# Five stages of the token order in both slot tables, and the output sums moved earlier, of a top-4 expert layer on one Trainium2 core

### What does this kernel compute?

```
x = x + attention(layernorm(x))        # touches the first 16 tokens of each sequence only
x = x + ffn(layernorm(x))              # 8 x 512 tokens of 256 numbers
ffn:  topk_idx, topk_w = route(tokens)             # 4 of 32 experts for each token
      hidden = silu(t @ gate_w[e].T) * (t @ up_w[e].T)     # 128 wide
      mixed  = sum over the 4 chosen e of topk_w * (hidden @ down_w[e].T)
      out    = mixed + shared_experts(tokens)
```

### What does the change do?

Both tables go by five stages of the token order (up to token tile 8, 16, 20, 24 and all), so that all pairs of tiles 1 to 8 are done by step 63, then 95, 111 and 127. The early table counts two stages, the late one five. PE gives the counts by stage with two small products more (L939 to L943 of before). 20 token tiles are summed in the loop, in ten pairs that start at the steps of `SUM_AT` and take four steps each; SP issues both loads of a pair behind `load_tile(SUM_AT + 6)`. Four more tiles (q = 20 to 23) go through the five early buffers too: they are loaded once the scatters of 127 steps have landed, and DVE sums them right behind the loop. The last eight are loaded and summed as the last 14 were. The first group of 8 tiles is stored in SP's loop, at step 110 of it, the next (9 to 16, 17 to 20) behind it.

```diff
-OUT_GROUPS = [(1, 9), (9, 17), (17, 19), (0, 1), (19, 25), (25, 28), (28, 30), (30, 32)]
-LOADS = TT - 18
+OUT_GROUPS = [(1, 9), (9, 17), (17, 21), (21, 25), (0, 1), (25, 28), (28, 30), (30, 32)]
+LOADS = TT - 24
-STAGES = [16, 24, TT]
+STAGES = [8, 16, 20, 24, TT]
-IN_LOOP = 18
-SUM_FROM = 101
-SUM_ORDER = [*range(1, IN_LOOP + 1), 0, *range(IN_LOOP + 1, TT)]
+SUM_AT = [72, 78, 84, 90, 104, 109, 114, 119, 124, 129]
+IN_LOOP = 2 * len(SUM_AT)
+BEFORE_END = 24
+SUM_ORDER = [*range(1, BEFORE_END + 1), 0, *range(BEFORE_END + 1, TT)]
+LOAD_AT = [at + 6 for at in SUM_AT]
...
-                q, rest = divmod(u - DONE_BY[0] - RING + 1, 2)
-                if q >= 0 and rest == 0:
-                    load_rows(q)
-            ...
+                if u in LOAD_AT:
+                    load_rows(2 * LOAD_AT.index(u))
+                    load_rows(2 * LOAD_AT.index(u) + 1)
+                if u == LOAD_AT[4]:
+                    sp.wait_ge(tile_summed, 8)
+                    store(*OUT_GROUPS[0])
+
+            sp.wait_ge(tile_summed, 16)
+            store(*OUT_GROUPS[1])
+            for k in range(OUTS):
+                sp.wait_ge(scattered[k], 16 * len(range(k, DONE_BY[3], OUTS)))
+            for q in range(IN_LOOP, BEFORE_END):
+                load_rows(q)
+            sp.wait_ge(tile_summed, IN_LOOP)
+            store(*OUT_GROUPS[2])
...
             def early_table():
-                seq(dve.tensor_tensor_scan(ends, chunk[:, 2, 0:E], counts, 0.0, ALU.add, ALU.add))
-                seq(dve.tensor_scalar(step, counts, -1.0, float(CAP_TILES), ALU.mult, ALU.add))
...
+                seq(dve.tensor_tensor(early_n, early_edges[:, E:], early_edges[:, 0:2 * E], ALU.subtract))
+                scan(early_ends, early_n, 2 * E)
...
             def late_table():
...
-                for a in range(0, L, E):
-                    ins = dve.tensor_tensor_scan(late_ends[:, a:a + E], chunk[:, 2, 0:E], late_n[:, a:a + E], 0.0, ALU.add, ALU.add)
-                seq(ins)
-                for a in range(E, L, E):
-                    seq(dve.tensor_scalar(late_ends[:, a:a + E], late_ends[:, a:a + E], late_ends[:, a - 1:a], None, ALU.add))
+                scan(late_ends, late_n, L)
                 yield
...
-                for c in range(2):
-                    ins = dve.tensor_scalar(late_passed[:, c, :], late_ends, iota_u[:, c:c + 1], -float(EARLY),
-                                            ALU.subtract, ALU.is_le)
+                pass_late(0)
                 yield
+                pass_late(1)
...
+            def pass_late(c):
+                seq(dve.tensor_scalar(late_passed, late_ends, iota_u[:, c:c + 1], -float(EARLY), ALU.subtract, ALU.is_le))
+                seq(dve.tensor_reduce(ecol[:, 4 + c:5 + c], late_passed, AX.X, ALU.add))
+                seq(dve.tensor_tensor(late_passed, late_passed, late_step, ALU.mult))
+                seq(dve.tensor_reduce(ecol[:, 6 + c:7 + c], late_passed, AX.X, ALU.add))
...
-                    elif SUM_FROM <= u < SUM_FROM + IN_LOOP * TOPK // 2:
-                        pair, k = divmod(u - SUM_FROM, TOPK)
-                        for q in (2 * pair, 2 * pair + 1):
-                            add_rows(q, k)
+                    for pair, at in enumerate(SUM_AT):
+                        if at <= u < at + TOPK:
+                            for q in (2 * pair, 2 * pair + 1):
+                                add_rows(q, u - at)
```

More of the change, by code:

```diff
@@ L100 @@
 BLANKS_AT = [5 + e * (EARLY - 6) // (E - 1) for e in range(E)]
-STAGES = [16, 24, TT]
+STAGES = [8, 16, 20, 24, TT]
 DONE_BY = [(TOPK * P * t + E * (P - 1)) // P for t in STAGES[:-1]]
-IN_LOOP = 18
-SUM_FROM = 101
-SUM_ORDER = [*range(1, IN_LOOP + 1), 0, *range(IN_LOOP + 1, TT)]
+SUM_AT = [72, 78, 84, 90, 104, 109, 114, 119, 124, 129]
+IN_LOOP = 2 * len(SUM_AT)
+BEFORE_END = 24
+SUM_ORDER = [*range(1, BEFORE_END + 1), 0, *range(BEFORE_END + 1, TT)]
 EARLY_LOADS = 5
-assert STAGES[0] == PARTS[1][1] - 1 and DONE_BY[-1] < FIXED and SUM_FROM + IN_LOOP * TOPK // 2 <= FIXED
+LOAD_AT = [at + 6 for at in SUM_AT]
+assert STAGES[:2] == [PARTS[0][1] - 1, PARTS[1][1] - 1] and STAGES[3] == BEFORE_END and DONE_BY[3] < FIXED
+assert all(at - RING + 1 >= DONE_BY[[2 * pair + 2 <= t for t in STAGES].index(True)] for pair, at in enumerate(LOAD_AT))
+assert SUM_AT[-1] + TOPK <= FIXED and LOAD_AT[-1] < FIXED
 SOON = {TT - 1: 6}
@@ L619, in _ @@
                 sp.wait_ge(scattered[k], 16 * len(range(k, FIXED, OUTS)))
-            for q in range(IN_LOOP, TT):
+            for q in range(BEFORE_END, TT):
                 load_rows(q)
-            for a, b in OUT_GROUPS[2:]:
+            for a, b in OUT_GROUPS[3:]:
                 sp.wait_ge(tile_summed, SUM_ORDER.index(b - 1) + 1)
@@ L937, in rank @@
                                     stop=True, skip_group_check=True)
[L938 to L943, removed]
+                    if part == 1:
+                        pe.matmul(early_totals_ps[:, 0:E], ones_b[:, :], prefix[part][:, :, 0], start=True, stop=True,
+                                  skip_group_check=True)
+                        ins = pe.matmul(early_totals_ps[:, E:], ones_b[:, :], prefix[part][:, :, b - a], start=True, stop=True,
+                                        skip_group_check=True)
+                    elif part:
+                        pe.matmul(total_ps, ones_b[:, :], prefix[part][:, :, b - a], start=True, stop=True, skip_group_check=True)
+                        for k in (2, 3):
+                            ins = pe.matmul(mid_totals_ps[:, (k - 2) * E:(k - 1) * E], ones_b[:, :],
+                                            prefix[part][:, :, STAGES[k] + 1 - a], start=True, stop=True, skip_group_check=True)
                 else:
@@ L1344, in know_next @@
             def know_next():
-                dve.tensor_copy(e_row[:, 8, :], mid_total_ps)
+                dve.tensor_copy(counted[:, 2 * E:4 * E], mid_totals_ps)
                 seq(dve.tensor_tensor(next_slot[:, :], total_ps, first_slot[:, :], ALU.add))
[L1349 to L1360, removed]
@@ L1362, in early_counts, with rows_of @@
-            def early_counts():
[L1364 to L1367, removed]
-            def early_table():
-                seq(dve.tensor_tensor_scan(ends, chunk[:, 2, 0:E], counts, 0.0, ALU.add, ALU.add))
-                seq(dve.tensor_scalar(step, counts, -1.0, float(CAP_TILES), ALU.mult, ALU.add))
[L1373 to L1376, removed]
+            def rows_of(k, n):
+                return e_row[:, k:k + n, :].rearrange("p k e -> p (k e)")
@@ new lines, in _, with scan @@
+            total, L = e_row[:, 0, :], len(STAGES) * E
+            counted = rows_of(1, len(STAGES))
+            taken = chunk[:, 1, :]
+            spare = small[:, :, :].rearrange("p a n -> p (a n)")
+            early_edges = rows_of(6, 3)
+            early_number = early_edges[:, E:].bitcast(I32)
+            early_n, early_ends, early_step, early_passed = (spare[:, 2 * E * k:2 * E * (k + 1)] for k in range(4))
+            before = spare[:, 8 * E:10 * E + 1]
+            def scan(ends, n, width):
+                for a in range(0, width, E):
+                    ins = dve.tensor_tensor_scan(ends[:, a:a + E], chunk[:, 2, 0:E], n[:, a:a + E], 0.0, ALU.add, ALU.add)
+                seq(ins)
+                for a in range(E, width, E):
+                    seq(dve.tensor_scalar(ends[:, a:a + E], ends[:, a:a + E], ends[:, a - 1:a], None, ALU.add))
@@ L1399, in late_table @@
                 yield
-                seq(dve.tensor_tensor(counted[:, 2 * E:], total, first_slot[:, :], ALU.subtract))
+                seq(dve.tensor_tensor(counted[:, 4 * E:], total, first_slot[:, :], ALU.subtract))
                 seq(dve.tensor_scalar(late_number, counted, float(P - 1), None, ALU.add))
```

71 lines of the change are left out of this document (38 added, 33 removed).

### What does the profiler show before the change?

One profiled execution on the slowest core, in us unless ns is written; L12 is line 12 of the kernel. 1 busy time (PEld: TensorE's weight loads), 2 busy tenths in 40 slices (PEclk: granted clock), 3 DMA queues, 4 the chain that ended last, 5 costly groups with the idle time before them and its releaser, 6 DMA issues.

```text
span 478.9 us, 9278 instructions
## 1 busy us (share of the span) xinstructions
PE 372.5 (78%) x2363; PEld 302.2 (63%) x2363; DVE 300.5 (63%) x1010; ACT 239.2 (50%) x611; POOL 298.0 (62%) x437
## 2 busy tenths in 40 slices
PE   0668989997888673479999999999999788969000
PEld 0544757573455251468899999999999677967000
DVE  3878877759988342147588854444444676858197
ACT  1546755585735552344565665666566444435000
POOL 5410888888888888688776766666666445446100
PEclk9999988999999899589999999999999989889655
DMA  7980123522386387648987755555556887687696
GB/s 173 282 257 2 60 105 108 190 106 111 113 330 235 113 331 258 230 148 272 303 273 230 228 172 157 180 167 174 167 158 208 275 287 220 214 292 225 224 407 200
DMA packets 46457, 98.01 MB, mean 205 GB/s; under 512 B 8633, under 2 KB 30782, under 8 KB 44992
## 3 DMA queue, kind: packets, MB, share of 16 engines
q1 hardware_dynamic: 33392, 62.70, 41.9%
q0 software_dynamic: 12720, 34.62, 19.4%
q10 hardware_dynamic: 288, 0.03, 0.0%
HBM read 53.93 MB, written 44.57 MB: 206 GB/s over the span
## 4 chain that ended last, share of the span: by engine, by line
PE 15%; issue 14%; POOL 13%; DVE 8%; DMA 8%; DVEq 1%; SPq 0%; ACT 0%; POOLq 0%; ACTq 0%
POOL pairs_dram L714 11%; PE two_banks L1127 8%; DVE x_sb L1731 6%; PE two_banks L1140 4%; DMA pairs_dram<-routing,loopb 2%; PE two_banks L1114 2%; DMA routing<-pairs_dram 2%; DMA loopb<-pairs_dram 2%; POOL slots_dram L706 1%; DVE staged_w L1757 1%; DMA gu_w<-pairs_dram 1%; DMA slots_dram<-loopb,slot_i 1%; DVEq L1748 1%; DVE routing L1717 1%; PE two_banks L963 0%
## 5 line engine op out<-in xcount | busy, mean ns | idle before, releaser
L714 POOL DMA_INDIRECT pairs_dram<-routing,loopb x137 | 139.3, 1017 | 85.7 <-issue 60.0
L1127 PE MATMUL two_banks<-routing,staged_w 128*128 128x128 f32 x1096 | 150.7, 282 | 2.7 <-ACT routing L855 1.7
L706 POOL DMA_INDIRECT slots_dram<-loopb,slot_i x128 | 128.1, 1001 | 27.0 <-issue 26.0
L1127 PEld LDWEIGHTS two_banks<-routing,staged_w 128*128 128x128 f32 x1096 | 138.6, 198 | 3.6 <-ACT routing L855 2.1
L1140 PE MATMUL two_banks<-dn_w,routing 128*128 x274 | 85.3, 394 | 15.1 <-DVE routing L1717 15.1
L1717 DVE TENSOR_TENSOR routing<-routing,two_banks 128x128 f32<-128x128 f32 x137 | 38.9, 284 | 76.2 <-ACT routing L860 72.5
L1757 DVE COPY staged_w<-gu_w 128x512 f32 x137 | 65.2, 476 | 16.8 <-issue 8.4
L865 ACT ACTIVATE routing<-two_banks 128x256 f32<-128x256 f32 x137 | 52.5, 383 | 38.3 <-PE two_banks L1140 38.3
L860 ACT ACTIVATE routing<-two_banks 128x128 f32<-128x128 f32 x137 | 37.9, 277 | 66.7 <-PE two_banks L1127 66.5
L954 PE MATMUL two_banks<-gu_w,sgu_w 128*128 128x512 f32 (+1 forms) x128 | 64.7, 639 | 6.8 <-DVE loopb L1513 5.8
L1114 PE MATMUL two_banks<-ident,loopb 128*128 128x128 f32 x274 | 54.3, 282 | 10.8 <-DMA loopb<-slots_dram 10.5
(11 more groups left out here) (278 smaller groups left out, 405.5 us busy)
## 6 DMA issues: line engine op xcount, KB each, us to landing
loopb<-slots_dram SPq DMA_DIRECT2D x137, 128.5 KB, 2.7
gu_w<-pairs_dram SPq DMA_DIRECT2D x14, 512.0 KB, 9.0
routing<-pairs_dram SPq DMA_DIRECT2D x12, 512.0 KB, 4.5
slots_dram<-blank SPq DMA_DIRECT2D x33, 136.0 KB, 28.1
gu_w<-in_gate_up SPq DMA_DIRECT2D x2, 2048.0 KB, 11.1
loopb<-pairs_dram SPq DMA_DIRECT2D x6, 512.0 KB, 3.9
gu_w<-in_gate_up SPq DMA_DIRECT2D x1, 2560.0 KB, 9.5
pairs_dram<-routing,loopb POOLq DMA_INDIRECT x137, 3.4
```

The costliest lines, as they stand in the source:

```text
L706: pool.indirect_dma_start(out=slots_dram, out_offset=bass.IndirectOffsetOnAxis(ap=slot_i[:, at:at + 1], axis=0), in_=xg[:, r, :] if n < TT ...
L714: pool.indirect_dma_start(out=pairs_dram, out_offset=bass.IndirectOffsetOnAxis(ap=xg[:, place_of(u), D:ROW].bitcast(I32), axis=0), in_=yb[ ...
L1127: ins = pe.matmul(bank[2 + u % 2][:, m * P:(m + 1) * P], staged_w[:, u % 2, c, m * I:(m + 1) * I], xT[:, u % 2, c, :], start=(c == 0), sto ...
```

### How fast was the old version?

| | |
|---|---|
| Median of 3 runs | 484.57 us (483.71 to 491.29) |
| Profiled execution | 480.79 us, span 478.9 us |
| Granted PE clock, mean | 0.927 of full |
| PE, DVE, POOL, ACT busy | 78%, 63%, 62%, 50% of the span |
| DMA | 98.01 MB, 205 GB/s over the span |

### What happened to the run time?

Faster: a run takes 5.4% less time than it did.

| | before | after |
|---|---|---|
| Median | 484.66 us (483.71 to 491.29, 4 runs) | 457.09 us (456.55 to 457.39, 4 runs) |
| Profiled execution | 480.79 us, span 478.9 | 456.55 us, span 454.7 |
| Ratio | | 0.946, 95% interval 0.942 to 0.950 |

The kernel got 5.4% faster; forecast were 462 us in a range of 457 to 471. In the code after, `hidden` is L1741, the sums L1755, token loads L578 (early buffers) and L581, the stores L567, the scatters L719.

A forecast was written before the change was run, and what follows sets the result against it. PE bounds the loop while nothing is summed, late token rows slow it from step 101, and leftover sums bound the end; -9.5 - 17.1 + 2 + 0.3 + 1.4 = -22.9 us from 484.6 gives 461.7, said as 462, range 457 to 471.

The forecast's parts named there:

- 1.7 us of cost: Ahead of step 101: the early table costs 0.3 us and the late table 1.4 us.
- rival (d): Loop and tables: all waits go and the table is free, -26.6 us, 458 us; chance 0.09.
- 17.1 - 2 = 15.1 us: Loop from step 101: token-row waits and slow steps behind them go, 17.1 us, less 2 us of remaining waits.
- 9.65: Loop: lead in us of a pair's loads, issued behind the slot load of SUM_AT + 6, over its first sum.
- landing of 8.3 us: Loop: a pair's two loads take 7.3 us beside the loop's traffic, 8.3 us with a microsecond of latency.
- The DMA share, forecast 0.98: Loop from step 104: a pair every five steps fills the DMA engines, 0.59 + 3.0 / 7.7 = 0.98.
- 1.5 us of a late weight copy: Near the loop's end: a weight copy late behind PE itself, left standing at some 1.5 us, not counted as gain.
- The tail, 9.5 forecast: Behind the loop: eight of 14 tiles remain behind the last landing, 24 sums leave the path, gain 9.5 us.
- the cover's risk: Behind the loop: if loads of q = 20 to 23 come late, up to 6.4 of the 9.5 us come back.
- the cover held: Early table: up to 2.1 us of delay hidden behind waits for POOL's moves; cost 0.3 us, 2.1 without cover.
- The scatters, not longer: POOL in summed steps: sums delaying scatters 0.86 us each would cost 24 us over 40 steps; only a small chance.
- Rival (c): Loop: pair loads land over 9.65 us after issue, every pair holds DVE and PE, slower; with the scatters 0.05.

The follow-up runs named there:

- the least lead: Kernel after with both loads of a pair issued behind the slot load of SUM_AT + 12 (last three pairs + 12, + 11, + 7), not + 6: 501.81 us.
- 5.0 us of lead: Kernel after with a pair's loads issued behind the slot load of SUM_AT + 9 (last two pairs: steps 133 and 136), not + 6: 467.41 us.

### Why was the prediction right?

**The number, partly by luck.** Measured are 457.09 us, below the forecast's own bounds of 458 to 466 and at the very edge of the range. The profiled executions give 24.2 us where 22.9 were forecast, but term by term the errors are larger and cancel: 2.2 us more from the loop, 2.9 less from the tail, and 2.0 more ahead of step 101, where 1.7 us of cost were forecast and this pair of profiles shows a gain of 0.3. The other 3.3 us of the 27.6 come from counting from the median: before it lies 3.9 us above the profiled execution, after 0.5. The number is that of rival (d), but its mechanism isn't what happened: the waits went, and the tables were not free.

**The waits, right; the lead and the landing, both mis-sized.** The step that carried the forecast said that the rows are late because they are asked for too late, and that more lead ends the waits. The kernel before with more lead, and the kernel after with less of it, show it from both sides. The term was 17.1 - 2 = 15.1 us and measured 17.3. But the prediction let SP come to every slot load 6.65 us after the hidden product of the step 16 before, and in the dense part it comes later. So the 1.95 us of lead that it gave to every second tile of before aren't in the trace. By the start of the pair's first sum, the second loads of the four pairs that wait for them lead by -0.1, 1.5, 1.0 and -0.6 us (in the earlier trace rows the first of these is issued at 370.94, for a sum wanted at 370.83), and those of the other five by 4.1 to 10.3. In the kernel after the last five pairs have 6.0 to 7.0 us and not 9.65. With the landing of 8.3 us that the prediction took for a pair, they would all have been late; it was 3.9 to 6.9. The microsecond of latency in that 8.3 stands in no row. One error made up for the other.

**The DMA share, forecast 0.98.** The stretch from 370 to 425 us ran at 0.87. Beside the loop's 0.59 and 182 GB/s that is (0.87 - 0.59) x 55 = 15.4 us for (293 - 182) x 55 us = 6.1 MB, an estimate of 2.5 us a MB or 1.3 us a tile (the slot loads, which end some ten steps early, make it a rough one), where the prediction had 2.9 and 1.5. The price was a little high; the traffic was too. The prediction put 16 loads and 2.6 MB of stores into the last 60 us of the loop, but SP issues the last four loads and the last store only from 419.80 to 421.88 us, so most of those 2.6 MB move behind it. The pair that was late by 0.6 us is the tenth, which had one of the short leads, 6.4 us. The 1.5 us of a late weight copy that I let stand didn't come back either.

**The tail, 9.5 forecast, 6.6 measured.** The sums count as forecast: 24 of them less, and the 16 behind the loop are hidden. What I hadn't priced is the last scatter, 2.1 of the 2.9 us: I had put the cover's risk on the loads of q = 20 to 23, and they came in time, but they and a store of 0.5 MB are issued 6 to 8 us before the last scatter, and its landing went from 2.8 to 4.9 us. Without the loads it is 2.4 us, without the store 2.9, one profile each. Another 0.5 us is the late load that ends the last wait, which landed in 5.73 us for 5.25.

**The tables, nearly right.** The forecast was 1.4 us for the late table and 0.3 for the early one. By the traces it is 1.1 us between steps 0 and 16, of which some 0.8 are left at step 101 (means of 168.0 us from step 0 to it with three stages and 168.8 with five, in the profiles without waits before step 101). Step by step, in the first two profiles, it is as forecast in steps 6 and 7, 1.2 and 0.4 us more than before for 1.1 and 0.3, and step 5 gives 0.5 back, for which the forecast had nothing. What the early table costs can't be read, since the time of step 0 differs by more than that between profiles of one kernel. The rows of the new late table have the forecast prices: five scans, four operations that hand on an end, and in step 6 the new products and reductions:

```profile
214.40 0.69 DVE L1373 TENSOR_TENSOR_SCAN small<-chunk,e_row 128x32 f32<-128x32 f32 x5
215.12 1.08 DVE L1376 TENSOR_SCALAR small<-small 128x32 f32<-128x32 f32 x4
...
218.91 0.32 DVE L1423 TENSOR_TENSOR small<-small,e_row 128x160 f32<-128x160 f32 x1
```

The early table takes 3.6 us where it took 2.4, 1.2 us more for the 1.7 forecast, and attention's reciprocal stands behind it as before; ACT then waits 10.34 us for the same moves as in the earlier trace rows, so the cover held:

```profile
146.06 0.22 DVE L1390 TENSOR_TENSOR small<-e_row 128x64 f32<-128x64 f32 x1
...
149.49 0.14 DVE L1406 TENSOR_SCALAR ecol<-ecol 128x1 f32<-128x1 f32 x1
...
150.15 0.25 DVE L1689 RECIPROCAL staged_w<-staged_w 128x16 f32<-128x16 f32 x1
```

**The scatters, not longer.** Scatters on POOL from 365 us on:

```profile
L719 POOL DMA_INDIRECT pairs_dram<-routing,loopb x41: 983/985/1192, 365.0 to 427.7; - x41
```

Median 985 ns, as in the earlier trace rows, beside 24 steps with two sums each. By the Trainium skill, page "SBUF — State Buffer", section "Who interferes with whom", a DVE instruction with two SBUF inputs contends with a GpSimd instruction that reads SBUF. Each of these sums has two SBUF inputs, but the durations of the scatters show nothing of it: from 260 to 310 us, without sums, their median is 1008 ns.

**The slower side.** Rival (c) put the turning point at 2.5 us of waiting for each of ten pairs, 24.9 us in all. With the least lead the kernel waits 37.8 us and is 17 us slower than before; by (c) it would have been 37.8 - 24.9 = 13 slower. Rival (c) counts the waits alone, and slower steps behind them come on top.

### What carries over to other kernels?

A wait for a transfer that was issued long before is a question of lead: take the time at which the issuing queue comes to the load, by what it waits for itself, and compare it with the landing time under load. That time isn't fixed: here SP came 6 to 8 us behind a step in the first five pairs, and 10 us behind it in the dense part. Moving the consumer by a few steps can be worth more than a new schedule of all of it. And work that is filled into a wait at the end of a loop brings its transfers with it, and they can delay the very transfer that ends the wait.

### What did the runs show that I had not expected?

The landing time of an indirect scatter of 0.13 MB on POOL's queue depends on what SP issued before it, and how long before. The last scatter lands in 2.1 to 2.8 us when SP's last issue is 8 us back (three profiles), and in 2.9 behind four loads of which the last is 6.9 us back. Behind four loads and a store of 0.5 MB it is 4.9 and 4.5 us with the store 5.8 us back, 3.4 with it 6.8 back (5.0 us of lead), and 2.35 with it 7.5 back (0.4 us of lead). A store of 1 MB 1.4 us back makes it 6.4. That fits traffic still under way in the DMA engines, but no run moved the store alone in time, so it is a reading and not shown.

With the DMA engines at a share of 0.87 and 293 GB/s, PE's pace hardly suffered: of the 35 steps from 101 on, three took over 2 us, one of 2.1 at step 103 and the two from 413.75 to 418.11 us.
